# Extra matmuls of constants on TensorE, in the weight fold and in the first tile of a three-layer block

**Profile.** How to read it: one execution, slowest core, us unless ns; L and a number is a source line. 1 busy time by engine, 2 the same in 40 slices (tenths; PEclk the granted TensorE clock), 3 DMA queues, 4 the chain that set the end, 5 groups by cost and what they waited for, 6 DMA issues and landing times.

```text
span 805.3 us, 16266 instructions
## 1 busy us (share of the span) xinstructions
PE 657.9 (82%) x6211; PEld 534.6 (66%) x6211; DVE 427.3 (53%) x1100; ACT 288.5 (36%) x798; POOL 291.3 (36%) x279
## 2 busy tenths in 40 slices
PE   6995786899999998999899899899874068888840
PEld 4884565787877776787686686686754067777730
DVE  1255474565676675576477577466662323334325
ACT  1122464237336336237237236336121033333310
POOL 3114397211214414313412511400303247777760
PEclk9985556999999999899899999899999579999985
DMA  7946993999001101100200200100101069999978
GB/s 202 305 122 158 235 235 82 285 305 301 5 2 47 41 2 50 37 3 25 62 2 7 81 2 2 67 2 2 64 2 50 23 168 300 303 297 295 302 119 260
DMA packets 99131, 97.61 MB, mean 121 GB/s; under 512 B 26382, under 2 KB 92992, under 8 KB 99056
## 3 DMA queue, kind: packets, MB, share of 16 engines
q1 hardware_dynamic: 86160, 78.21, 33.7%
q0 software_dynamic: 12288, 17.95, 10.2%
q10 hardware_dynamic: 608, 0.42, 0.2%
HBM read 62.32 MB, written 35.19 MB: 121 GB/s over the span
## 4 chain that ended last, share of the span: by engine, by line
PE 49%; DVE 18%; issue 11%; DMA 8%; ACT 6%; POOL 4%; SPq 2%; another core or an unknown queue 2%; POOLq 0%; DVEq 0%; PEldq 0%; ACTq 0%
PE bank L1140 5%; PE bank L1174 5%; PE bank L1142 5%; PE bank L1141 5%; PE bank L1159 4%; PE bank L1206 4%; DMA expert_sums<-Wh,etok 4%; POOL expert_sums L543 4%; PE bank L1195 3%; PE bank L1243 3%; PE bank L1188 2%; PE bank L1129 2%; PE bank L1117 2%; DVE nmax L828 1%
## 5 line engine op out<-in xcount | busy, mean ns | idle before, releaser
L543 POOL DMA_INDIRECT expert_sums<-Wh,etok x64 | 98.9, 1545 | 37.0 <-issue 23.2
L607 ACT ACTIVATE pr<-bank,nmax 128x257 f32<-128x257 f32 x128 | 61.1, 477 | 92.8 <-DVE nmax L828 91.4
L486 POOL DMA_INDIRECT expert_rows<-h,slot x64 | 62.6, 978 | 87.5 <-DVE slot L919 70.4
L1140 PE MATMUL bank<-space,Wh 128*128 128x128 f16 x512 | 88.3, 219 | 6.7 <-DVE X L926 4.2
L1142 PE MATMUL bank<-space,Wl 128*128 128x128 f16 x512 | 88.2, 219 | 0.0
L1141 PE MATMUL bank<-space,Wh 128*128 128x128 f16 x512 | 88.1, 219 | 0.0
L1206 PE MATMUL bank<-Cr,pT 128*128 128x64 f32 x512 | 77.6, 278 | 5.3 <-DVE On L838 4.5
L469 POOL TENSOR_TENSOR Cr<-C,Ct 128x192 f32<-128x192 f32 x64 | 38.5, 625 | 119.5 <-PE bank L1206 118.2
L828 DVE TENSOR_REDUCE nmax<-bank 128x1 f32<-128x257 f32 x128 | 53.3, 418 | 49.1 <-PE bank L1188 46.9
L1206 PEld LDWEIGHTS bank<-Cr,pT 128*128 128x128 f32 x512 | 73.7, 208 | 6.9 <-issue 6.0
L477 POOL TENSOR_TENSOR On<-Cr,pr 128x256 f32<-128x256 f32 x32 | 20.7, 646 | 145.5 <-ACT pr L607 145.5
(11 more groups left out here) (176 smaller groups left out, 1408.2 us busy)
## 6 DMA issues: line engine op xcount, KB each, us to landing
ring<-L_ffn_gate_up_proj_dram SPq DMA_DIRECT2D x64, 192.0 KB
expert_rows<-h SPq DMA_DIRECT2D x8, 1284.0 KB, 17.4
Wh<-expert_rows SPq DMA_DIRECT2D x64, 160.5 KB
ring<-L_ffn_down_proj_dram SPq DMA_DIRECT2D x64, 96.0 KB
expert_sums<-h SPq DMA_DIRECT2D x4, 1152.0 KB, 13.1
Wl<-expert_sums SPq DMA_DIRECT2D x16, 256.0 KB, 5.9
C<-ctx_dram SPq DMA_DIRECT2D x24, 128.0 KB, 3.7
space<-L_xattn_Wo_dram SPq DMA_DIRECT2D x8, 256.0 KB, 5.1
```

The costliest lines, as they stand in the source:

```text
L486: e.indirect_dma_start(XE[:, :], bass.IndirectOffsetOnAxis(ap=slot[:, k:k + 1], axis=0), h3[:, :], None, bounds_check=E * CAP - 1, oob_is_ ...
L543: e.indirect_dma_start(Y[n % NY][:, :], bass.IndirectOffsetOnAxis(ap=etok[:, n % 4:n % 4 + 1], axis=0), ye[:, n % 4], None, bounds_check=Y ...
L607: e.activation(pr[:, s, :], bank[r % 2][:, 0:NL], ACT.Exp, bias=nmax[:, s:s + 1], accum_out=rsum[:, s:s + 1]).then_inc(expd, 1)
L1140: e.matmul(dst, ah, bh, start=first and n == 0, stop=False)
```

**Starting point.**

- time, median of 3 runs: 804.91 us (802.9 to 808.73)
- the profiled execution's own time: 807.22 us
- its span in the profile: 805.3 us
- TensorE matmuls busy: 657.9 us, 82% of the span, 6211 instructions
- TensorE weight loads busy: 534.6 us, 66%
- VectorE busy: 427.3 us, 53%
- mean granted TensorE clock: 0.894
- chain that ended last: PE 49%, DVE 18%, issue 11%, DMA 8%, ACT 6%, POOL 4%

**Computes.**

```python
x = x + xattn(layernorm(x), ctx_512, Wq, w_kc_q, w_kc_kv, W_qr, W_kr, Wo)
x = x + attn(layernorm(x), codes, scales, biases)
x = x + ffn(x, router_weight, gate_up_proj, down_proj)

# xattn, 16 heads of 128, latent context of 257 x 64 for each batch
q_big  = einsum('bshk,hkq->bshq', (hidden_q @ Wq.T), w_kc_q)
q_r    = einsum('bshq,hqr->bhsr', q_big, W_qr)
k_r    = einsum('bld,hdr->bhlr', kv_rope, W_kr)
attn   = softmax(einsum('bhsr,bhlr->bhsl', q_r, k_r))
ctx_c  = einsum('bhsl,bld->bhsd', attn, kv_rope)
out    = einsum('bhsd,hkd->bshk', ctx_c, w_kc_kv).reshape(b, s, H * K) @ Wo.T
# attn: 16 heads of 128 over 32 tokens, each weight = codes * scales repeated over 32 rows
# ffn: top 8 of 64 experts, 128 rows at most each, silu(g) * u, 96 hidden
```

**Modification.** A helper issues matmuls of 128 columns of two constant half-precision (bf16) arrays into a bank of PSUM; nothing reads what they write. Four stand behind each head's two products of Q, four behind each head of M except the group's last, and in each of the first tile's 21 steps eight stand behind the scores and six behind the sum.

```diff
+            def keep_busy(n, to):
+                for _ in range(n):
+                    e.matmul(to[:, 0:P], ones16[:, :], before[:, :], start=True, stop=True)
+
             def rope_transposes(g):
...
                 for h in range(GH):
                     for c in range(2):
                         ins = e.matmul(bank[0][:, h * DC:(h + 1) * DC], fkqT[:, h, c, :], fG[:, h, c, :], start=c == 0, stop=c == 1)
+                    keep_busy(4, bank[1])
                 ins.then_inc(f_q, 1)
...
                 for h in range(GH):
                     for c in range(DCH):
                         ins = e.matmul(bank[7][:, c * 256 + h * DC:c * 256 + (h + 1) * DC], fWq[g % 2][:, h, c * P:(c + 1) * P], fQ[:, h, :], start=True, stop=True)
+                    if h < GH - 1:
+                        keep_busy(4, bank[1])
                 ins.then_inc(f_m, 1)
...
                         if r < ROWS:
                             score_row(i, r)
+                        if i == 0:
+                            keep_busy(8, SBANK[1])
                         if 2 <= r <= ROWS + 1:
                             transpose_row(i, r - 2)
                         if 3 <= r <= ROWS + 2:
                             sum_row(i, r - 3)
+                        if i == 0:
+                            keep_busy(6, SBANK[1])
```

**Forecast.** The prediction took TensorE, with its swinging clock, to bound the fold, and weight transfers to bound the first tile up to 120 us. Fold -1 and tile -2 us from 804.9 us gave 802 us, between 789 and 818.

**After the run.** Run time went up by 1.7%.

The changed kernel took 813.46 us (median of 10 runs, 807.14 to 821.15) against 803.91 us for the kernel before (10 runs, 793.38 to 810.54): ratio 1.0168, 95% interval [1.0108, 1.0228]. On a second occasion the unchanged text of the changed kernel gave 1.0102 [1.0063, 1.0140]. It is slower, by 1.0 to 1.7%. The profiled execution took 809.33 us, 2 us more than that of the kernel before, so one pair of traces shows only a part of the loss.

What follows compares the result with a forecast made beforehand.

Steps and rivals of the forecast that it cites:

- The price of a filler: Fold and first tile: 0.055 us per matmul at full clock; a group gains 1.5 us, a step 0.8; half clock 3.1 and 1.5.
- Fold, a gain of 1 us, since group 1 would be lifted by 4 us for 1.5: Fold: group 1 wins 2.5 us, group 2, already fast, loses 1.5, groups 0 and 3 near zero; sum -1 us.
- Group 0 was slow at the start: Fold: group 0, like group 3, starts slow, turns fast part way and comes out near zero.
- First tile, transfers hide the fillers while the clock rises: First tile, up to 120 us: the weights' transfers, 237 GB/s from 103 us, hide the fillers if the clock rises.
- Behind the transfers a gain of 7.1 us for a price of 4.8: First tile's end: last rows save 3.5 us, query products 1.7, output products 1.9, against 0.8 for each of about six steps.
- The strongest way to slower, 822 us, if the clock in the first tile is not lifted: First tile: rows take 3.4 us, sixteen 54 instead of 43; last steps add 4, fold 3; slower by over 1% had 0.30.
- What the change adds: Fold and first tile: 28 fillers in each of four groups, 14 in each of 21 steps, 406 in all; no old work goes.

**Why the prediction was wrong.**

The prediction was 802 us, 3 us faster than before, by a gain of 1 us in the fold and 2 us in the first tile; the kernel was slower, at a ratio of 1.0168 [1.0108, 1.0228], and of 1.0102 [1.0063, 1.0140] when it was timed again. Two steps failed: the gain from lifting the clock in the fold did not come, and the place of the added instructions in TensorE's stream was put at nothing.

**The main cause.** The change costs TensorE in two ways, and no gain was measured against them. The first, which traces and times both show, is where the borders between blocks of TensorE's instructions come to lie. The instructions arrive in blocks of 256, and a tile's small score products are 256 instructions issued in 1.3 us. At such a gap the next block's first instruction came 2.9 to 3.8 us after the border before it with nearly idle queues, and 5.9 to 6.4 us with full ones, so a border near the start of that burst leaves TensorE waiting at the next. The change is 812 instructions, three blocks and 44 more, and the 44 put borders there in the second and third tile: the two traces of the changed kernel had 3.6 and 4.7 us of such gaps, against 1.5 us in both of the kernel before. That the gaps follow the border is shown: with the fillers gone and 44 or 76 instructions put into an early wait, they came at the same places, and with 76 the kernel without any filler was 1.6% slower (1.0163 [1.0107, 1.0219]), no less than the kernel that had the first tile's 294 fillers and the same borders (1.0130 [1.0067, 1.0193]). With the 44 of the change itself, and no filler, the ratio was 1.0058 [0.9982, 1.0133].

The second way is the fillers' own work. With 384 of the 406, and the blocks where they were, the ratios were 1.0078 [1.0033, 1.0122] and 1.0077 [1.0036, 1.0118] on two occasions. This part is less firm than it looks: the medians of all runs give 1.0049 and 1.0023, and the fold's fillers alone gave 1.0013 [0.9967, 1.0058].

How the loss is shared is not settled. On one chip the medians of all runs were 802.08 us before, 803.92 with 384 fillers, 806.61 with these and the borders moved by 44, and 809.30 for the change, which has 22 more fillers: steps of 1.8, 2.7 and 2.7 us, where single runs of the change lie between 801.6 and 818.7 us. The step for the borders is near the 2.9 us more of gaps in the one trace (2.7 + 1.7 against 1.5 us), but the ratios with and without it, 1.0093 and 1.0077, are within each other's intervals.

**Step by step.**

- *The price of a filler*, 0.055 us at full clock and twice that at half: right. The stretch of a group's products, from the first of Q to the start of the last of M and 28 fillers longer, went from 4.67 to 6.24 us where all of it ran at full clock (1.57 more) and from 8.77 to 11.76 us at half clock (2.99 more), against 1.5 and 3.1 forecast.
- *Fold, a gain of 1 us, since group 1 would be lifted by 4 us for 1.5*: wrong. The stretches were 8.77, 8.49, 4.67 and 8.77 us before, and 10.50, 9.47, 6.24 and 11.76 us after; group 1 lost 1.0 us, and group 3, which begins after a wait of TensorE, stayed at half clock throughout and paid 3 us (groups counted from 0). Over all traces the sum of the four was 26.5 to 34.8 us without fillers in the fold and 32.1 to 38.0 us with them. A part came back between the groups: from one stretch's end to the next's start it was 7.3, 6.3 and 8.2 us before and 5.3, 5.3 and 7.4 us after, 3.8 us less. Over all traces the fold's last product ended between 65.3 and 79.5 us without its fillers and between 68.9 and 76.5 us with them, and with the fold's fillers alone the ratio was 1.0013 [0.9967, 1.0058]. The step that failed is the lift: in no group did it return what the fillers took. How far the groups' clocks differ by chance is shown by the kernel before, whose group 1 ran at full clock in its second trace with no filler at all (4.67 us).
- *Group 0 was slow at the start*: right, but not by the clock's own row, which says 1.00 there. The first record of the clock stands at 33.5 us, and the level written ahead of it is not what the matmuls ran at: that group's sixteen matmul instructions for Q took 3.60 us, as at half clock (3.68 us at 64.2 us), against 1.93 at full.
- *First tile, transfers hide the fillers while the clock rises*: right. Granted clock 0.57 before and 0.91 after, length 57.8 and 57.2 us. In the kernel before, a tile that began 9.9 us sooner at the same 0.57 ended only 4.0 us sooner (63.7 us long), so its matmuls alone don't set its length.
- *Behind the transfers a gain of 7.1 us for a price of 4.8*: the gain was mis-sized. The query products fell by 1.68 us as forecast, the output products by 0.53 and not by 1.9 us, and the clock had fallen to 0.50 again from 140.5 to 143.9 us; and the tile also waits for ScalarE and VectorE: in the changed kernel TensorE still waited 4.9 us in it for the copy of the transposed probabilities. The tile was 0.6 us shorter, not 2, and two traces of the kernel before differ by more than that, so even the 0.6 is no measured gain.
- *The strongest way to slower, 822 us, if the clock in the first tile is not lifted*: it was lifted, and the kernel was slower all the same. With the tile's fillers alone the tile took 57.7 us. The chance of 0.30 for slower by over 1% stood beside this way alone, and not beside the borders.
- *What the change adds*: the sum had the fillers' time in the array and nothing for 812 instructions in the stream. This is the step whose absence left the forecast without a way to the measured side: the gaps at the moved borders were 2.1 and 3.2 us longer than before.

What stays open: where the time of the 384 fillers lies, and whether it is 0.8% or less. The fold's products took longer in their two traces, 35.4 and 32.1 us against 30.7 and 26.5 before, but neither part of the whole did: 146.0 and 142.7 us to the first tile's last output product against 147.7 and 143.7, and 652.2 and 656.1 us from there against 657.6 and 657.3. But the profiled executions of that kernel took 799.98 and 800.71 us where its medians are 804.22 and 803.92, and one execution's fold differs from another's by up to 10 us at the first score (89.9 and 80.0 us in two traces of the kernel before). So single traces don't resolve 6 us here.

**What to carry to other kernels.**

Work put in to hold TensorE's clock has to be priced against a stage that TensorE itself ends: here a tile at 0.91 instead of 0.57 of full clock was 0.6 us shorter, as TensorE waited for transfers and other engines in it. Every instruction added to a straight-line program also moves the block borders of all that follows, so look for dense bursts of tiny matmuls (here 256 instructions in 1.3 us) and for "issue" waits at or behind them; a test with a few harmless instructions in an early wait tells such a shift from the work itself. And where two executions differ by more than the effect, take the size from repeated times and only the place from traces, and see whether the size holds when other runs are counted: here 384 fillers cost 0.8% by the ratios and 0.2 to 0.5% by the medians of all runs.

**What the runs showed of the hardware.**

- An instruction block of TensorE (256 instructions, 16,384 bytes in a transfer of 0.9 to 1.7 us) can be late. With queues full (349 GB/s between 177 and 184 us) the block began to move 3.4 us after the border had been passed and the gap was 4.6 us; with queues idle (4 GB/s at 235 us) it began 0.8 us after and the gap was 1.9 us. TensorE went on 1.4 us after the transfer's end in both. It matters where a border lies: in the kernel before, one stood 76 instructions into the burst at 177 us, the next was reached 6.9 us later, and there was no gap; moved to the burst's first instruction it gave 4.6 us.
- A gap of this kind can have a second price in the granted clock: 0.58 in the 4 us behind the long one, 0.52 in the 3.5 us behind the short one. It is not there each time: of the 15 gaps before 600 us in the eleven traces, 8 have a fall to 0.50 in them or within 2 us behind, and 7, one of 2.7 us among them, have none. "TensorE: Matmul & The Clock Gate", Part 1, of the Trainium skill says that idleness returns the array to 1.2 GHz; the traces agree at those 8 gaps and not at the other 7.
- The clock's rows can't be read before the first record, at 33.5 us in the kernel before: 64-column instructions took as long at a written 1.00 (16 in 3.60 us at 20.57 us) as at 0.50 (3.68 us at 64.2 us). The same part of that page of the Trainium skill warns that clock records have been seen to be unreliable; here they are missing rather than wrong.
- Executions of one kernel differ in the fold by which groups happen to run at full clock: group 1 of the kernel before took 8.49 us in one trace and 4.67 us in the other, for the same instructions.
